# Weights cast straight into SBUF in every batch, and the spectrum row of frequency 1024 stored as one row

**Profiler page.** The page is one execution under the profiler, slowest core; times in us unless marked ns, Lnnn a source line. Parts: engine busy times, 40 slices in busy tenths (PEclk is TensorE's granted clock), DMA queues, the critical chain, the costliest instruction groups (busy, mean ns, idle before and its releaser), DMA issues.

```text
span 2787.4 us, 33782 instructions; the slowest of 8 cores (2751.6 to 2787.4 us)
## 1 busy us (share of the span) xinstructions
PE 2601.2 (93%) x13088; PEld 1225.0 (44%) x13088; DVE 982.6 (35%) x1464; ACT 563.7 (20%) x648; POOL 187.2 (7%) x372
## 2 busy tenths in 40 slices
PE   2987729999999989999999999999999999999999
PEld 1544304444445444444445544444445544444443
DVE  7462201245234622126424623125523553122112
ACT  5332201023004241013203332103201522101110
POOL 5002000012000110002000020002100010000000
PEclk9999869999999999999999999999999999999999
DMA  9999997247347252337357144326535426222212
GB/s 225 127 127 160 170 116 207 102 155 208 104 146 111 99 177 92 111 126 206 117 143 166 61 143 156 101 91 202 168 115 181 72 95 200 100 96 76 76 68 99
DMA packets 162179, 369.11 MB, mean 132 GB/s; under 512 B 67558, under 2 KB 67686, under 8 KB 160678
## 3 DMA queue, kind: packets, MB, share of 16 engines
q1 hardware_dynamic: 138166, 269.41, 34.3%
q0 software_dynamic: 7728, 51.40, 12.2%
q10 hardware_dynamic: 16128, 46.14, 4.2%
HBM read 324.17 MB, written 90.45 MB: 149 GB/s over the span
## 4 chain that ended last, share of the span: by engine, by line
PE 83%; DVE 5%; DMA 5%; another core or an unknown queue 4%; issue 2%; ACT 1%; POOL 1%; DVEq 0%; ACTq 0%; SPq 0%; POOLq 0%
PE pw L521 41%; PE pw L532 24%; PE pw L465 4%; PE pw L699 3%; PE pw L453 3%; DMA rW<-Wo_s 2%; PE pw L506 1%; PE pw L457 1%; DMA rS<-gu_s 1%; DVE idx_u L853 1%; DVE rN L854 1%; DVE max L852 1%; DMA oc_s<-rF 1%; DMA rH<-x 1%
## 5 line engine op out<-in xcount | busy, mean ns | idle before, releaser
L521 PE MATMUL pw<-xnT,rS 128*128 128x512 bf16 x6144 | 1349.4, 382 | 86.7 <-ACT rF L1129 52.4
L521 PEld LDWEIGHTS pw<-xnT,rS 128*128 128x128 bf16 x6144 | 600.9, 98 | 821.8 <-issue 115.2
L532 PE MATMUL pw<-rW,rH 128*128 128x512 bf16 x3072 | 674.1, 379 | 0.0
L845 DVE TENSOR_TENSOR rH<-pw,rH 128x1024 bf16<-128x1024 f32 x192 | 235.0, 1224 | 749.2 <-PE pw L521 707.2
L532 PEld LDWEIGHTS pw<-rW,rH 128*128 128x128 bf16 x3072 | 296.3, 98 | 361.7 <-issue 12.7
L1065 ACT ACTIVATE rH<-pw 128x1024 bf16<-128x1024 f32 x192 | 196.4, 1023 | 1271.7 <-PE pw L521 1233.6
L977 DVE SCALAR_TENSOR_TENSOR rN<-pw,rN 128x1024 f32<-128x1024 f32 x64 | 78.4, 1225 | 533.1 <-PE pw L536 533.1
L465 PE MATMUL pw<-rH,rW 128*128 128x512 bf16 x512 | 119.4, 386 | 7.2 <-issue 6.2
L453 PE MATMUL pw<-rH,rW 128*128 128x342 bf16 x512 | 115.1, 312 | 0.1
L699 PE MATMUL pw<-rF 128*128 128x512 bf16 x512 | 111.2, 379 | 0.0
L1034 ACT CAST rH<-pw 128x768 bf16<-128x768 f32 x32 | 25.3, 799 | 333.8 <-DVE rN L982 275.6
(11 more groups left out here) (175 smaller groups left out, 1498.9 us busy)
## 6 DMA issues: line engine op xcount, KB each, us to landing
rS<-gu_s SPq DMA_DIRECT2D x192, 512.0 KB, 4.3
rN<-x SPq DMA_DIRECT2D x112, 512.0 KB, 3.8
out<-rN ACTq DMA_DIRECT2D x64, 512.0 KB, 2.7
rW<-wd_s SPq DMA_DIRECT2D x12, 2048.0 KB, 15.2
rW<-W_s SPq DMA_DIRECT2D x24, 768.0 KB, 13.5
gu_s<-gu POOLq DMA_DIRECT2D x24, 512.0 KB
xn_s<-rN ACTq DMA_DIRECT2D x48, 256.0 KB, 2.1
rH<-x SPq DMA_DIRECT2D x16, 512.0 KB, 13.2
```

What stands on the lines that cost most here:

```text
L521: m = t.matmul(pw[u.slot][:, HALF[eta]], gw[buf][:, g, dc, :], xnT[:, dc, at:at + 512], start=(dc == 0), stop=(dc == 7))
L532: t.matmul(pw[u.slot][:, HALF[eta]], hT[:, hc, i * 128:(i + 1) * 128], wd[:, hc, HALF[eta]], start=(hc == 0), stop=False)
L845: v.tensor_mul(hT[:, hc, :], pw[u.slot][:, :], hT[:, hc, :]) \
```

**Old kernel.**

| what | us |
|---|---|
| runs: lowest, median, highest of 3 | 2763.19, 3127.59, 3247.03 |
| profiled execution: its own time, and its span on the slowest core | 2788.96, 2787.4 |
| shortest span of a core in it | 2751.6 |
| TensorE matmul busy | 2601.2 (93%) |
| VectorE, ScalarE, GpSimd busy | 982.6, 563.7, 187.2 |
| time of the packets of SyncE's queue q1 and of GpSimd's q0, as shares of 16 DMA engines' span | 34.3%, 12.2% |

**Task.**

```python
x = query                                     # (32, 2048, 1024) float32
xn = layernorm(x)
q, k, v = (xn @ W + b for W, b in ((Wq, bq), (Wk, bk), (Wv, bv)))       # 16 heads of 64
qf, kf, vf = rfft(q), rfft(k), rfft(v)        # over the 2048 tokens: 1025 frequencies
idx = top_k(abs(qf).mean(-1), 64)             # 64 frequencies per head
attn = softmax((qf[idx].real * kf[idx].real).sum(-1) / 8)
out_freq = broadcast(qf.mean(frequencies)); out_freq[idx] = attn * vf[idx].real
attention = irfft(out_freq) @ Wo + bo
ffn = (silu(xn @ w_gate.T) * (xn @ w_up.T)) @ w_down.T   # int32 weights / 127, hidden 3072
return x + attention + ffn
```

**Patch.** W, Wo and the down weights are cast from their float32 and int32 inputs directly into `rW` in every batch, by GpSimd's queue; the DRAM copies `W_s`, `Wo_s` and `wd_s` and SyncE's loads from them are gone. The gate/up copy `gu_s` stays; its last six casts stand at other places in GpSimd's program. The spectrum's row of frequency 1024, which SyncE stored element by element out of `xr`, is now transposed by TensorE into a PSUM buffer ("ny"), copied by ScalarE into one SBUF row, and stored from there.

```diff
@@ tensor_program
             for c in range(8):
-                if b == 0:
-                    t.wait_ge(w_cast[c], 16)
-                else:
-                    t.wait_ge(w_ld[c], 16 * b)
+                t.wait_ge(w_cast[c], 16 * (b + 1))
                 project_q(b, c)
                 spectrum_rows(b, c)
+            u = begin("ny", b)
+            for dc in range(8):
+                m = t.transpose(pwb[u.slot][0:1, dc * 128:(dc + 1) * 128], xr[:, dc, 1024:1025],
+                                identb[:])
+            m.then_inc(full[u.slot], 1)
...
-            t.wait_ge(wo_ld, 16 * (b + 1))
+            t.wait_ge(wo_cast, 16 * (b + 1))
...
-            t.wait_ge(wd_ld, 16 * 3 * (b + 1))
+            t.wait_ge(wd_cast, 16 * 6 * (b + 1))
@@ scalar_program
+            if b > 0:
+                for i in range(2):
+                    s.wait_ge(out_st[i], 16 * 8 * b)
+            u = filled("ny", b)
+            s.copy(xrow_last, pwb[u.slot][0:1, 0:1024]).then_inc(free[u.slot], 1)
...
-            s.wait_ge(nyq_st, 16 * (b + 1))
             silu(0, 0)
-            if b > 0:
-                for i in range(2):
-                    s.wait_ge(out_st[i], 16 * 8 * b)
@@ sync_program
-                filled("o", b - 1, 1, 7)
-                q.wait_ge(ws_cast, 16)
-                for i in range(8):
-                    q.dma_start(out=wqkv_flat[i], in_=W_s[i]).then_inc(w_ld[i], 16)
...
-            read_out("rb", b, 7)
-            q.dma_start(out=xf_s[1024:1025, 0:D].rearrange("o (a p) -> (o p) a", p=128),
-                        in_=xr[:, :, 1024], allow_slow_non_contiguous=True).then_inc(nyq_st, 16)
             for kc in range(8):
                 read_out("xt", b, kc)
...
+            read_out("ny", b)
+            q.dma_start(out=xf_s[1024:1025, 0:D], in_=xrow_last).then_inc(nyq_st, 16)
...
-            filled("kv", b, 7)
-            if b == 0:
-                q.wait_ge(wo_cast, 16)
-            q.dma_start(out=wo, in_=Wo_s.rearrange("(a p) c -> p a c", p=128)).then_inc(wo_ld, 16)
-            if b > 0:
-                load_wd(1)
-                load_wd(2)
...
-            if b > 0:
-                load_wd(0)
...
-                if b == 0 and hc in (16, 18, 20):
-                    i = (hc - 16) // 2
-                    q.wait_ge(wd_cast, 16 * (i + 1))
-                    load_wd(i)
@@ gpsimd_program
+        def cast_w(i):
+            g.dma_start(out=wqkv_flat[i], in_=W_in[i]).then_inc(w_cast[i], 16)
+        def cast_wo():
+            g.dma_start(out=wo, in_=Wo_in.rearrange("(a p) c -> p a c", p=128)) \
+                .then_inc(wo_cast, 16)
+        def cast_wd(i):
+            g.dma_start(out=wd[:, i * 4:(i + 1) * 4, :],
+                        in_=wd_in[i * 512:(i + 1) * 512, :].rearrange("(a p) c -> p a c", p=128)) \
+                .then_inc(wd_cast, 16)
+        def cast_gu(hc):
+            if hc >= 2:
+                g.wait_ge(gu_cast[hc % 2], 16 * (hc // 2))
+            g.dma_start(out=gu_s[hc], in_=gu_in[hc]).then_inc(gu_cast[hc % 2], 16)
...
-        for hc in range(24):
-            if hc < 2:
-                g.wait_ge(w_cast[6 + hc], 16)
-            else:
-                g.wait_ge(gu_cast[hc % 2], 16 * (hc // 2))
-            g.dma_start(out=gu_s[hc], in_=gu_in[hc]).then_inc(gu_cast[hc % 2], 16)
-            if hc == 17:
-                g.dma_start(out=Wo_s, in_=Wo_in).then_inc(wo_cast, 16)
-                chosen_rows(0)
+        for hc in range(18):
+            cast_gu(hc)
         for b in range(NB):
             if b > 0:
-                chosen_rows(b)
+                filled("o", b - 1, 1, 7)
+                for i in range(8):
+                    cast_w(i)
+            chosen_rows(b)
+            if b == 0:
+                cast_gu(18)
+                cast_gu(19)
+            filled("kv", b, 7)
+            cast_wo()
             chosen_cosines(b)
-            if b == 0:
-                for i in range(3):
-                    if i:
-                        g.wait_ge(wd_cast, 16 * i)
-                    rows = slice(i * 1024, (i + 1) * 1024)
-                    g.dma_start(out=wd_s[rows, :], in_=wd_in[rows, :]).then_inc(wd_cast, 16)
-                g.wait_ge(wd_cast, 16 * 3)
-                g.dma_start(out=W_s, in_=W_in).then_inc(ws_cast, 16)
+            for i in range(2, 6):
+                if b == 0:
+                    cast_gu(18 + i)
+                cast_wd(i)
+            filled("y", b, 7)
+            cast_wd(0)
+            cast_wd(1)
             if b + 1 < NB:
                 for t in range(16):
                     rstds(b + 1, t)
```

More of the change, by code:

```diff
@@ L175, in plan_psum @@
             p.fill("xt", b, c)
+        p.fill("ny", b)
         chunks(b, 0, 1)
@@ L249, in build_program @@
     out_d = nc.dram_tensor("out", [NB, 16, 128, D], F32, kind="ExternalOutput").ap()
-    W_s = nc.dram_tensor("W_s", [8, 128, 3072], BF16, kind="Internal").ap()
-    Wo_s = nc.dram_tensor("Wo_s", [D, D], BF16, kind="Internal").ap()
     gu_s = nc.dram_tensor("gu_s", [24, 128, 2048], BF16, kind="Internal").ap()
-    wd_s = nc.dram_tensor("wd_s", [HID, D], BF16, kind="Internal").ap()
     xn_s = nc.dram_tensor("xn_s", [16, 128, D], BF16, kind="Internal").ap()
@@ L311, in build_program @@
     gu_cast = [E(nc.semaphore(f"gu{i}_cast")) for i in range(2)]
-    ws_cast = E(nc.semaphore("ws_cast"))
     xs_ld = [E(nc.semaphore(f"xs{i}_ld")) for i in range(12)]
@@ L322, in build_program @@
     inv_ld = E(nc.semaphore("inv_ld"))
-    w_ld = [E(nc.semaphore(f"w{i}_ld")) for i in range(8)]
-    wo_ld = E(nc.semaphore("wo_ld"))
-    wd_ld = E(nc.semaphore("wd_ld"))
     gw_ld = [E(nc.semaphore(f"gw{i}_ld")) for i in range(4)]
@@ L405, in build_program @@
     inv = rN[:, 3080:3080 + IV_ALL]
+    xrow_last = rN[0:1, 6152:7176]
     v_sel = rN[:, 6152:7176].rearrange("p (i c) -> p i c", i=8)
@@ L1158, in load_x @@
             q.dma_start(out=dst, in_=x_in[b, t]).then_inc(ld, 16)
[L1160 to L1163, removed]
         def load_gw(b, j, hc):
@@ L1243, in sync_program @@
                 load_gw(b, 0, hc + 4)
-            filled("y", b, 7)
-            if b > 0:
-                load_wd(0)
             for r in range(8):
@@ L1346, in chosen_cosines, with filled @@
                     .then_inc(tsel_ld, 16)
+        def filled(*key):
+            g.wait_ge(full[use[key].slot], use[key].full)
+        def cast_w(i):
[11 more added lines that the diff above has]
+            g.dma_start(out=gu_s[hc], in_=gu_in[hc]).then_inc(gu_cast[hc % 2], 16)
         g.memset(nhalf[:], -0.5)
@@ L1363, in gpsimd_program @@
             if 8 <= t < 12:
-                for i in (2 * t - 16, 2 * t - 15):
-                    g.dma_start(out=wqkv_flat[i], in_=W_in[i]).then_inc(w_cast[i], 16)
+                cast_w(2 * t - 16)
+                cast_w(2 * t - 15)
         g.wait_ge(const_ld, 16 * 5)
         g.dma_start(out=xl[58:59, :], in_=b_in["bqk"]).then_inc(bias_ld, 16)
-        for hc in range(24):
-            if hc < 2:
-                g.wait_ge(w_cast[6 + hc], 16)
-            else:
-                g.wait_ge(gu_cast[hc % 2], 16 * (hc // 2))
-            g.dma_start(out=gu_s[hc], in_=gu_in[hc]).then_inc(gu_cast[hc % 2], 16)
-            if hc == 17:
-                g.dma_start(out=Wo_s, in_=Wo_in).then_inc(wo_cast, 16)
-                chosen_rows(0)
+        for hc in range(18):
+            cast_gu(hc)
         for b in range(NB):
             if b > 0:
-                chosen_rows(b)
-            chosen_cosines(b)
-            if b == 0:
-                for i in range(3):
-                    if i:
-                        g.wait_ge(wd_cast, 16 * i)
-                    rows = slice(i * 1024, (i + 1) * 1024)
-                    g.dma_start(out=wd_s[rows, :], in_=wd_in[rows, :]).then_inc(wd_cast, 16)
-                g.wait_ge(wd_cast, 16 * 3)
-                g.dma_start(out=W_s, in_=W_in).then_inc(ws_cast, 16)
+                filled("o", b - 1, 1, 7)
[7 more added lines that the diff above has]
+            cast_wo()
+            chosen_cosines(b)
+            for i in range(2, 6):
[5 more added lines that the diff above has]
+            cast_wd(1)
             if b + 1 < NB:
```

**Outcome.** The edit saved 3.6% of the run time.

The changed kernel is faster: the ratio of its time to that of the kernel before is 0.9639, with a 95% interval of 0.9609 to 0.967, so 3.6% or about 100 us. Its lowest time is 2664.13 us against 2763.19 us. (The medians over all executions, 2771.03 and 2948.05 us, contain executions in which one die's cores ran at a lower clock, so only the undisturbed ones are compared.)

The account below looks back on a forecast made before the run. TensorE was taken to bound the kernel, with only batch 0 held up by DMA. From 2763 us, minus 67 for two waits, plus 6 for later batches, gave about 2702, then 2698 as gate/up waits shrink; range 2665 to 2745.

Parts of the forecast that it names:

- sum of the gain: Batch 0: most of the 66.6 us of two TensorE waits comes back, less 6 us for the later batches.
- TensorE bounds the kernel and only batch 0 is held up: Whole kernel: TensorE is busy for 93% of the span, later batches run almost without a gap, DMA holds up batch 0.
- The two waits of batch 0, 66.6 us, come back but for 10 us, and the gate/up waits shrink by as much: Batch 0: waits of 52.4 and 14.2 us mostly return, perhaps 10 us stay; gate/up waits shrink by about as much.
- The element-wise store is taken out: Each batch: 1024 stores of two bytes give way to eight tiny transposes and one short copy; no time given.
- Wo is cast to DRAM and loaded back, 14.2 us: Batch 0: TensorE waits 14.2 us for Wo because it goes through DRAM; the change removes that way.
- The down casts share the engines with the stores of oc either way: Batch 0: down-weight casts still share the engines with the attention output's stores, so perhaps 10 us of waits stay.
- The price in batches 1 to 3: W hidden, Wo mostly, 6 us in all: Batches 1 to 3 read twice the bytes; W's cast is hidden, Wo's mostly; 2 us allowed per batch.
- The strongest way to the other side, W's cast at 120 us with eight cores at it: Three batch starts: W's cast takes 120 us, not 60; TensorE waits some 40 us each, about 2820 us; slower by over 2%: 0.04.

**Why the prediction had the direction right and the size wrong.**

The main cause of the gain is that batch 0 is 92 to 101 us shorter up to its first down tile, because the DMA work that filled its engines, and stood in front of the stores TensorE waits for (of the attention output, "oc"), is gone. Laid one upon the other, the parts move that tile so (medians of the eight cores): storing frequency 1024 as one row 16 us, casting W directly as well, which takes the 59.9 us cast to the DRAM copy out, 54 us, casting the down weights directly 16 us, casting Wo directly 11 us; 97 in all. The largest part is the cast of W that is no longer made in front of those stores. In whole times the one row alone is worth 1.0% (about 29 us), with W 2.5% (69 us), and the whole change 3.6% (100 us).

The prediction was 2698 us, with a range of 2665 to 2745 us; the ratio puts the change at 2663 us on that base, and its lowest time is 2664.13 us. It had the mechanism of the largest part right. The step that failed is its sum of the gain, which counted the two longest waits listed for batch 0 (52.4 us behind the copies of the attention output, 14.2 for Wo) and put two things at nothing: the element-wise store (16 us of batch 0, some 29 in all) and the busy time that TensorE spends at a fallen clock (11 to 21 us). Point by point:

- *TensorE bounds the kernel and only batch 0 is held up.* Right for batch 0, and on core 1 for the whole. It was not whole for core 7, the slowest: it took 651.5 to 656.7 us for each later batch, where core 1 took 644. After the change all take 644 to 647. Part of this goes back to the element-wise store: put back alone into the changed kernel it brought up to 652.5 us on some cores. Another part stands directly behind the projection of the chosen rows ("kv"), where ScalarE of core 7 waited 33.3 us in three for nothing that the profile names. Here is the first (start us, us, what, idle before):

```profile
1009.75 0.37 SPq L1237 DMA_DIRECT2D rW<-Wo_s  x1
1009.82 0.27 ACT L1103 COPY rN<-pw 128x128 f32<-128x128 f32 x1 [11.14 <-remote]
1010.17 5.79 SPq L1161 DMA_DIRECT2D rW<-wd_s  x2
```

  This wait was seen only in kernels that load the down weights there, and not on every core of them: with nothing but the cast to `W_s` moved, one core had it, once, for 7.2 us. The loads of Wo and the down weights go out when it ends, so their traffic did not cause it. What did stays open.

- *The two waits of batch 0, 66.6 us, come back but for 10 us, and the gate/up waits shrink by as much.* The mechanism was right: with nothing but the cast to `W_s` moved away, core 1's wait behind the oc copies fell from 45.5 to 9.5 us. The size was near: on core 7 the waits behind the oc copies fell from 55.2 us (ScalarE's and VectorE's) to 6.1, and those for Wo and for gate/up weights (14.2 and 12.3) went, 75.6 us in all; on core 1 it was 70.2. (The forecast of 2698 counts the gate/up waits twice, against the 10 us that stay and again from 2702 to 2698.) What the sum missed is that it took listed waits alone. Where TensorE had idled it also worked at a lower granted clock (0.63 from 360 to 425 us on core 1): behind a wait of 40.62 us 16 matmuls of 512 columns took 6.09 us there, where 32 take 7.07 at the higher of the chip's two levels, 1.2 and 2.4 GHz. TensorE's busy time fell by 21.2 us on core 7 (2601.2 to 2580.0) and by 11.5 on core 1 (2589.9 to 2578.4), with 32 matmuls more.

- *The element-wise store is taken out.* This was said and given no time. While its 1024 elements of two bytes are in flight, the DMA engines of core 1 move 35 GB/s for some 30 us at a share of 0.85, one gap between two gate/up casts was 32.01 us on core 7, and TensorE, VectorE and ScalarE stand for up to 13.8 us without a named wait. Put in by itself in the kernel before, the one row gave 29 us; taken out of the changed kernel it cost 13 us by the ratios. The Trainium skill, page "DMA: Bandwidth & Descriptors", section "Rules for kernel authors", says that a strided last dimension becomes one descriptor for each element and should be made contiguous; the trace agrees: with the one row it has 4156 packets under 512 B fewer (67558 to 63402) for the 4 x 1024 elements, and moves 143 GB/s in that stretch.

- *Wo is cast to DRAM and loaded back, 14.2 us.* As a term by itself this was wrong. With W and the one row already changed, casting Wo directly took its wait from 13.5 to 2.1 us and gave no time, since the wait behind oc rose from 9.4 to 27.0 us. When one shared resource is full, a wait that is removed moves to the next thing in line. With the down weights cast directly too, putting Wo back cost 10 to 14 us, as a wait for gate/up weights.

- *The down casts share the engines with the stores of oc either way.* They do, but not at the same price. With the down weights through DRAM three stores on the chain took 54.9 us, with the down weights cast into SBUF 28.6 to 32.0. Which property of the cast does it, its destination, the way its rows are cut or when its parts go out, was not tried.

- *The price in batches 1 to 3: W hidden, Wo mostly, 6 us in all.* W and Wo cost nothing that the trace shows: the first use of W stands 26.2 us behind the last down tile before and after, and no wait for W or Wo is in TensorE's list. The down weights are not waited for either. The same page of the Trainium skill, section "Issuing engines are not separate DMA queues", says that transfers of all issuing engines run on the same 16 DMA engines and interleave; the runs agree where it hurts: with Wo on GpSimd's queue and the down weights on SyncE's, the cosine rows behind Wo came late in every batch (14.6 us in four waits), and with all three in order on GpSimd's queue they did not, nor with Wo on SyncE's queue and the down weights on GpSimd's.

- *The strongest way to the other side, W's cast at 120 us with eight cores at it,* did not happen: no chunk of W landed more than 49.2 us behind its issue on any core, and none was late.

**What to carry to other kernels.**

A stretch in which the DMA engines are full is costed by what fills it, not by the waits listed in it: add what each transfer there takes, look for a rate that falls while the share stays high (here that was a store cut into two-byte pieces), and add the busy time that a fallen clock inflates. A cast made once and kept in DRAM is not free when it is made at the time of the worst congestion; a cast repeated where the engines have room cost nothing here. A transfer that is needed soon should not stand behind a large one in its queue while another queue moves what is needed later. Read the waits of several cores before calling the later batches clean, and the order in time before calling a transfer the cause of a wait.

**What the hardware showed that was not expected.**

- 2 KB stored element by element took the rate of core 1 from over 140 GB/s to 35 GB/s for about 30 us (19 to 55 over the eight cores), and to 43 when put back into the changed kernel. While it ran the compute engines stood, too, without a wait that the profile names.
- A 256 KB store landed in 2.0 us (median of a later batch of the kernel before), in 8 to 12 us beside casts into SBUF, and in over 21 us (two of three) beside casts to DRAM. In the changed kernel the stores of the later batches take 7.5 to 8.0 us beside the down weights' casts, and TensorE does not wait for them.
- The same 6 MB cast of W, moved 101 to 127 us later, took 18.5 to 20.4 us from TensorE right behind the down tiles in its new place, although nothing had waited for DMA there before.
- The kernel before spread widely over the cores (spans 2751.6 to 2787.4 us in one execution), the changed one hardly (2656.7 to 2662.6).
